# Writing out a step loop, and transposing tokens by DMA instead of TensorE and ScalarE, in a graph and mixture-of-experts kernel

### What is the reference?

```python
# shapes: x [128 graphs, 128 nodes, 256] f32, adj [128, 128], Wr [256, 8],
#         W1 [8, 256, 1024], W2 [8, 1024, 256]
def _layernorm(x, axis=-1, eps=1e-05):
    m = jnp.mean(x, axis=axis, keepdims=True)
    v = jnp.var(x, axis=axis, keepdims=True)
    return (x - m) / jnp.sqrt(v + eps)

def _L0_gnn_ref(x, W1, W2, b):              # called with W1 = W2 = adj
    A = jnp.einsum('od,bdn->bon', W1, x)
    C = jnp.einsum('od,bdn->bon', W2, x) + b[None, :, None]
    pre = A[:, :, None, :] + (C - A)[:, :, :, None]
    return jnp.max(jax.nn.relu(pre), axis=-1)

def _moe(x, Wr, br, W1, b1, W2, b2):
    E, K, CAPF = (8, 2, 1.25)
    xf = x.reshape(-1, d)
    logits = xf @ Wr + br
    probs = jax.nn.softmax(logits, axis=-1)
    topk_p, topk_i = jax.lax.top_k(probs, K)
    topk_w = topk_p / (jnp.sum(topk_p, axis=-1, keepdims=True) + 1e-09)
    cap = max(1, int(math.ceil(CAPF * float(N * K) / float(E))))
    # place of each token in its expert's buffer, in order; what exceeds cap is dropped
    ...
    expert_in = jnp.zeros((E * cap, d), xf.dtype).at[slot_safe].set(xf[tok], mode='drop').reshape(E, cap, d)
    h = jax.nn.gelu(jnp.einsum('ecd,edf->ecf', expert_in, W1) + b1[:, None, :], approximate=False)
    expert_out = (jnp.einsum('ecf,efd->ecd', h, W2) + b2[:, None, :]).reshape(E * cap, d)
    contrib = expert_out[jnp.where(keep, slot, 0)]
    return jnp.zeros((N, d), xf.dtype).at[tok].add(contrib * w_norm[:, None])

x = x + _L0_gnn_ref(_layernorm(x), adj, adj, gnn_b)
x = x + _moe(_layernorm(x), Wr, br, W1, b1, W2, b2)
```

### What was edited?

Every step is written out on every engine, in place of the loop over steps 24 to 119. The transposes of `rec` by TensorE into PSUM and ScalarE's copy of them to `xta` are left out; instead SyncE issues a transposing DMA from `rec` in SBUF to `xta` in SBUF, in step t for graph t + 1 (and in step 0 for graph 0 as well), as the last issue of the step. `xta` has four buffers instead of two.

```diff
--- before.py
+++ after.py
@@ -93,22 +93,8 @@
 
 def steps(eng, body):
 
-    def run(u0, u1):
-        for u in range(u0, u1):
-            for i in range(UNROLL):
-                if UNROLL * u + i < STEPS:
-                    body(Step(i, u))
-
-    def loop(u0, u1):
-        with eng.Fori(0, u1 - u0) as reg:
-            for i in range(UNROLL):
-                body(Step(i, u0, reg, u1 - u0))
-
-    full = (LAG + 3) // UNROLL + 1
-    drain = GRAPHS // UNROLL
-    run(0, full)
-    loop(full, drain - 1)
-    run(drain - 1, STEPS // UNROLL + 1)
+    for t in range(STEPS):
+        body(Step(t % UNROLL, t // UNROLL))
 
 
 def build(nc, x, adj, gnn_b, Wr, br, W1, b1, W2, b2, out):
@@ -140,7 +126,7 @@
         xin = sb("xin", [P, 8, D], F32)
         xs = sb("xs", [P, 2, D], F32)
         rec = sb("rec", [P, 8, ROW], U16)
-        xta = sb("xta", [P, 2, 4 * P], F16)
+        xta = sb("xta", [P, 4, 4, P], F16)
         stats = sb("stats", [P, 4, 6], F32)
         mv = sb("mv", [P, 4, 2], F32)
         var_eps = sb("var_eps", [P, 2], F32)
@@ -189,7 +175,6 @@
         ps1 = [ctx.enter_context(nc.psum_tensor(f"ps1_{k}", [P, 2 * SLOTS], F32)) for k in range(4)]
 
         psy = ctx.enter_context(nc.psum_tensor("psy", [P, 2, D], F32))
-        ps_xta = ctx.enter_context(nc.psum_tensor("ps_xta", [P, 4 * P], F16))[:]
         psa = ctx.enter_context(nc.psum_tensor("psa", [P, 512], F32))
         ps_lg = psa[:, 0:2 * E]
         ps_gnn = psa[:, 2 * P:2 * P + D]
@@ -202,6 +187,7 @@
         const_in = sem("const_in")
         x_in = [sem(f"x_in{k}") for k in range(4)]
         w_in = [sem(f"w_in{k}") for k in range(4)]
+        xta_in = [sem(f"xta_in{k}") for k in range(4)]
         meta_in = [sem(f"meta_in{k}") for k in range(4)]
         xt_in = [sem(f"xt_in{k}") for k in range(4)]
 
@@ -228,8 +214,6 @@
         xs_done = sem("xs_done")
         rec_hi = sem("rec_hi")
         rec_done = sem("rec_done")
-        xta_psum = sem("xta_psum")
-        xta_done = sem("xta_done")
         gnn_done = sem("gnn_done")
         amax_done = sem("amax_done")
         amax_mid = sem("amax_mid")
@@ -307,6 +291,13 @@
                 tiles = src[:, bass.DynSlice(t0, 2), :] if st.reg is not None else src[:, t0:t0 + 2, :]
                 sp.dma_start(xin[:, 2 * pair:2 * pair + 2, :], tiles).then_inc(x_in[pair], 16)
 
+            def xta_load(st, off):
+                slot = st.slot(off, 4)
+                if st.later(off, 4):
+                    sp.wait_ge(gnn_done, st.val(off, plus=-3))
+                sp.wait_ge(rec_done, st.val(off, plus=1))
+                sp.dma_start_transpose(xta[:, slot], rec[:, st.slot(off, 8), 0:2 * D].bitcast(F16)).then_inc(xta_in[slot], 16)
+
             def w_load(k):
 
                 if k >= 4:
@@ -380,6 +371,10 @@
                     t0 = st.val(1)
                     dst = dst[bass.DynSlice(t0, 1)].rearrange("t p c -> (t p) c") if st.reg is not None else dst[t0]
                     sp.dma_start(dst, src).then_inc(init_out[st.slot(1, 4)], 16)
+                if st.reg is None and st.first == 0:
+                    xta_load(st, 0)
+                if st.at(-1, GRAPHS):
+                    xta_load(st, -1)
                 if st.reg is None and st.first == GRAPHS + 2:
 
                     sp.wait_ge(counts_done, 1)
@@ -493,12 +488,6 @@
             act.activation(b1_col[:], ps1[1][:, 0:E * FC], ACT.Copy).then_inc(act_set, 1)
 
             def body(st):
-
-                if st.at(0, GRAPHS):
-                    act.wait_ge(xta_psum, st.val(0, plus=1))
-                    if st.later(0, 2):
-                        act.wait_ge(gnn_done, st.val(0, plus=-1))
-                    act.activation(xta[:, st.slot(0, 2), :], ps_xta, ACT.Copy).then_inc(xta_done, 1)
 
                 if st.i % GROUP == 0 and st.at(GROUP, GRAPHS):
                     act.wait_ge(diff_done, st.val(GROUP, GROUP, 1, 1))
@@ -946,13 +935,6 @@
                 if st.at(LAG + 1, NF):
                     e_down = load_expert(pe, st, LAG + 1)
 
-                if st.at(0, GRAPHS):
-                    pe.wait_ge(rec_done, st.val(0, plus=1))
-                    for c in range(4):
-                        ins = pe.transpose(ps_xta[:, c * P:(c + 1) * P], rec[:, st.slot(0, 8), c * P:(c + 1) * P].bitcast(F16),
-                                           ident[:])
-                    ins.then_inc(xta_psum, 1)
-
                 off = LAG
                 if st.at(off, NF):
                     slot = st.slot(off, 4)
@@ -976,12 +958,13 @@
 
 
                 if st.at(0, GRAPHS):
-                    pe.wait_ge(xta_done, st.val(0, plus=1))
+                    pe.wait_ge(rec_done, st.val(0, plus=1))
+                    pe.wait_ge(xta_in[st.slot(0, 4)], st.val(0, 4, 16, 16))
                     if st.later(0, 1):
                         pe.wait_ge(amax_done, st.val(0))
                     slot = st.slot(0, 8)
                     products(ps_lg,
-                             [(xta[:, st.slot(0, 2), c * P:(c + 1) * P], wr16[:, c % 2, :]) for c in range(4)])
+                             [(xta[:, st.slot(0, 4), c, :], wr16[:, c % 2, :]) for c in range(4)])
                     hi, lo = (rec[:, slot, k * D:(k + 1) * D].bitcast(F16) for k in range(2))
                     products(ps_gnn, [(adj_t[:, 0], hi), (adj_t[:, 0], lo), (adj_t[:, 1], hi)]).then_inc(gnn_done, 1)
```

### What did one profiled run look like?

How to read it: one execution, slowest core, us unless ns; L and a number is a source line. 1 busy time by engine, 2 the same in 40 slices (tenths; PEclk the granted TensorE clock), 3 DMA queues, 4 the chain that set the end, 5 groups by cost and what they waited for, 6 DMA issues and landing times.

```text
span 1746.7 us, 54499 instructions
## 1 busy us (share of the span) xinstructions
PE 1563.7 (90%) x14695; PEld 1366.3 (78%) x14696; DVE 1199.1 (69%) x4195; ACT 938.3 (54%) x1905; POOL 925.6 (53%) x827
## 2 busy tenths in 40 slices
PE   2116999998999899998999899998999999999996
PEld 1005888787878787887878787887878888888886
DVE  7898777676867677676767677776767776443332
ACT  5554555455555554655546464554555565445552
POOL 5675655454655646554555555554546655533333
PEclk9999999999999999999999999999999999999999
DMA  6554444354545445454445444454545555633332
GB/s 213 167 182 122 94 97 95 82 95 79 94 95 99 93 81 99 87 96 78 97 84 97 89 97 95 85 94 80 97 79 95 100 94 85 126 51 56 52 53 28
DMA packets 281177, 165.12 MB, mean 95 GB/s; under 512 B 192208, under 2 KB 270480, under 8 KB 280720
## 3 DMA queue, kind: packets, MB, share of 16 engines
q0 software_dynamic: 51168, 70.16, 23.2%
q1 hardware_dynamic: 229680, 90.87, 23.0%
HBM read 35.96 MB, written 89.61 MB: 72 GB/s over the span
## 4 chain that ended last, share of the span: by engine, by line
PE 88%; DVE 6%; issue 4%; DMA 1%; POOL 0%; SPq 0%; POOLq 0%; ACT 0%; DVEq 0%
PE ps L896 42%; PE psy L1001 41%; PE psa L896 3%; PE ps_xta L952 2%; DMA records<-rec,dest 1%; DVE xs L580 1%; DVE w_all L841 1%; DVE xin L880 0%; DVE rec L594 0%; DVE r_W L679 0%; DMA b_bc<-in_L_ffn_b 0%; DVE rec L708 0%; DVE s_a L681 0%; DVE rec L707 0%; PE pss L938 0%
## 5 line engine op out<-in xcount | busy, mean ns | idle before, releaser
L460 POOL DMA_INDIRECT out<-res,tok x270 | 457.9, 1696 | 679.2 <-DVE res L834 574.1
L896 PE MATMUL ps<-xt,w_all 128*128 128x256 f16 x6480 | 753.1, 278 | 0.0
L1001 PE MATMUL psy<-w_all,hidden 128*128 x6480 | 729.4, 273 | 1.1 <-DVE res L822 1.1
L896 PEld LDWEIGHTS ps<-xt,w_all 128*128 x6480 | 640.2, 100 | 84.1
L1001 PEld LDWEIGHTS psy<-w_all,hidden 128*128 128x128 f16 x6480 | 632.4, 98 | 75.9 <-issue 1.3
L527 ACT ACTIVATE h<-ps,b_col 128x256 f32<-128x256 f32 x1080 | 435.4, 473 | 278.4 <-PE ps L896 229.5
L852 DVE SCALAR_TENSOR_TENSOR hidden<-h,hidden 128x512 f16<-128x512 f32 x540 | 349.1, 687 | 323.3 <-ACT hidden L542 317.5
L439 POOL DMA_INDIRECT records<-rec,dest x256 | 276.9, 1081 | 86.2 <-issue 79.8
L501 ACT ACTIVATE xta<-ps_xta 128x512 f16<-128x512 f16 x128 | 76.3, 596 | 458.0 <-PE ps_xta L952 458.0
L542 ACT ACTIVATE hidden<-h 128x512 f16<-128x512 f32 x540 | 312.0, 637 | 0.0
L822 DVE SCALAR_TENSOR_TENSOR res<-psy,b_bc 128x512 f32<-128x512 f32 x135 | 93.3, 691 | 84.7 <-PE psy L1001 71.0
(11 more groups left out here) (124 smaller groups left out, 885.8 us busy)
## 6 DMA issues: line engine op xcount, KB each, us to landing
xin<-in_x SPq DMA_DIRECT2D x64, 256.0 KB, 3.0
hidden<-in_L_ffn_W SPq DMA_DIRECT2D x32, 512.0 KB, 4.4
out<-xin SPq DMA_DIRECT2D x128, 128.0 KB
out<-res,tok POOLq DMA_INDIRECT x270
records<-rec,dest POOLq DMA_INDIRECT x256, 3.6
records<-pad_rec SPq DMA_DIRECT2D x18, 132.5 KB, 7.1
xt<-records SPq DMA_TRANSPOSE x135, 3.1
meta<-records SPq DMA_DIRECT2D x135, 9.0 KB
```

Of the source, the lines that this page charges most:

```text
L460: pool.indirect_dma_start(out=out, out_offset=bass.IndirectOffsetOnAxis(ap=tok[:, st.slot(off, 8), h:h + 1], axis=0), in_=res[:, slot, h, ...
L896: ins = pe.matmul(psum, a, b, start=n == 0, stop=n == len(parts) - 1)
L1001: ins = pe.matmul(psy[:, h, :], hidden[:, slot, k, c * SLOTS + h * P:c * SLOTS + (h + 1) * P], w, start=c == 0 and n == 0 and h == 0, stop ...
```

### How fast was the old version?

| | before |
|---|---|
| time, median of 3 | 1744.84 us (1744.6 to 1745.47) |
| profiled execution, its own time | 1748.44 us |
| span of its trace | 1746.7 us |
| PE busy | 1563.7 us (90%), 14695 matmuls |
| DVE busy | 1199.1 us (69%) |
| ACT busy | 938.3 us (54%), of it 76.3 us in 128 copies `xta<-ps_xta` |
| POOL busy | 925.6 us (53%) |
| chain that ended last | PE 88%, DVE 6%, issue 4%, DMA 1% |
| mean granted TensorE clock | 0.982 of full speed |
| DMA | mean 95 GB/s, `xt<-records` lands 3.1 us after its issue (median) |

### What was expected?

TensorE was taken to bound the kernel from step 18 to the end. 1744.8 us - 76 (loop) - 24 (transposes) + 4 (DMA queueing at the start) = 1649 us, range 1630 to 1690 us.

### What happened to the run time?

New time over old: 0.9451, so faster.

The changed kernel takes 1650.01 us (median of 4 runs, 1649.76 to 1650.33) against 1745.15 us before (4 runs on the same chip): a ratio of 0.9451, 95% interval 0.9435 to 0.9467, or 95 us faster. The span of its trace is 1648.0 us, against 1746.7 us before.

A forecast was written before the change was run, and what follows sets the result against it.

The forecast's parts named there:

- A turn of the loop leaves TensorE idle for 48 us in all: At the loop's turns: TensorE idle 4.4 us on average, 11 times, 48.5 us in all, gone with straight code.
- After each turn TensorE runs at a lower clock, 28 us: After each idle gap: up projection 7.80 instead of 5.40 us, transposes 0.40 instead of 0.22; 2.6 us a turn, 28 in all.
- The loop as a whole: All the loop's turns on TensorE: idle time and lower clock, 48 + 28 = 76 us gone once written out.
- The transposes hold TensorE back by 0.22 us in each of 110 steps, 24 us: Steps 18 to 127: transposes delay the up projection by 0.22 us a step; removing them saves 24 us.
- ScalarE's copies: Steps 18 to 127: ScalarE's copy of 0.6 us a step is off the path.
- The first 150 us get 4 us longer, as the DMA queues behind the weight loads: First 150 us: DMA queues behind 512 KB weight loads, logits may come later and hold VectorE back; 4 us added.
- The DMA lands in about 3.1 us, far ahead of its use: New DMA, half the size of the xt load that lands in 3.1 us, issued about 11 us ahead of use.
- The case in which the kernel would have become slower: Transposing DMA takes 12 us, logits wait 1.5 us in each of 128 steps: 1841 us; chance of slower 0.06.

### Why was the prediction right, and which terms were off?

The kernel was forecast at 1649 us (1630 to 1690) and takes 1650.01 us against 1745.15 us. The main cause of the 95 us is the loop: with all steps written out and nothing else changed the kernel took 1674.29 us against 1746.44, so three quarters of the gain come from the 11 jumps back to the start of the loop's body, at each of which TensorE stood idle for 4.4 us and then ran at half clock for a while. The other quarter is the work that left TensorE: with the DMA in place of the transposes and the loop kept (SyncE alone written out) it took 1725.33 us. 72.2 and 21.1 us add up to 93.3 us.

- **"A turn of the loop leaves TensorE idle for 48 us in all": right, and the idle time is the turn's.** The wait was counted as "issue", no engine or DMA being named. With the transposing DMA and the loop kept, the waits for "issue" still came to 46.7 us, now in front of the up projection. With TensorE alone written out they were gone. The page's part on DMA queues shows what a turn adds. The instruction queues of the kernel before, of the one with only TensorE written out, and of the one with all engines written out:

```profile
q8 instruction: 171, 2.80, 0.7%
q14 instruction: 158, 1.29, 0.3%
```

```profile
q8 instruction: 145, 2.38, 0.6%
q14 instruction: 158, 1.29, 0.3%
```

```profile
q8 instruction: 145, 2.38, 0.6%
q14 instruction: 103, 0.84, 0.2%
```

  Packets come first, then MB. Writing out TensorE alone lowers q8 and leaves q14, so q8 has TensorE's code: 26 packets and 0.42 MB less for 11 turns, 2.4 packets of 16 KB a turn. The written-out program is longer and yet loads less, which fits code being loaded anew at each jump back. With turns of 16 steps the count is 156, so 11 more for 4 turns, again 2 to 3 a turn; the idle time was 4.5 us a turn against 4.4, and the whole price 6.5 us against 6.6. The Trainium skill, page "Runtime: NRT & Kernel Launch", section "Instruction fetch mechanics", states that code comes in blocks of 16 KiB loaded ahead in sequence, and that a taken branch out of the blocks at hand has to wait for a load of the target's block. The packets of q8, 16 KB each, agree with it; those of q14 are 8 KB each and not 16, and there the measurement decides.

  How the packets lie in time shows that their transfer is not the whole of the wait. At the turn where TensorE is idle from 596.69 to 601.31 us, q8 has two packets that start in 595.4 to 597.5 us, none in 597.5 to 600.3 us, and one in 600.3 to 601.3 us:

```profile
q8 instruction: 2, 0.03, 9.5%
```

```profile
q8 instruction: 1, 0.02, 5.9%
```

  The first two have landed by 597.49 us, the third is under way from 600.34 to 601.28 us. All 11 turns look like this: the first two have landed 3.0 to 3.9 us before TensorE goes on, and the third ends only after TensorE has started again in 9 of them, so there it cannot be what TensorE waited for. With turns of 16 steps a packet lands 3.1 us before TensorE goes on at each of the 4 turns. So the idle time belongs to the jump back, but no trace here shows what fills the 3 us after the first two packets have landed, and that part of the cause stays open.

- **"After each turn TensorE runs at a lower clock, 28 us": right in kind, a little too large.** The windows of the kernel before, ahead of a turn, and from the turn's first matmuls on (granted clock third from the end):

```profile
590.00:596.00 6.00, 6.00 (x59) 5.14 (x58) 4.56 (x16) 3.10 (x7) 4.78 (x5) 1.00 0.52 94
601.50:606.00 4.50, 4.50 (x25) 3.25 (x24) 2.63 (x8) 3.42 (x5) 0.00 (x0) 0.50 0.62 149
606.00:612.00 6.00, 6.00 (x61) 5.28 (x60) 3.11 (x11) 5.33 (x12) 4.07 (x4) 0.95 0.41 48
```

  The clock is 1.00 (2.4 GHz) before the idle time and 0.50 (1.2 GHz) after it, and 25 matmuls fit into 4.5 us where the changed kernel runs 43 in the same window. The Trainium skill, page "TensorE: Matmul & The Clock Gate", section "Part 1: The HAM clock gate", says that "the default state is throttled, and activity releases the throttle"; this trace agrees: half clock after 4.6 us of idle time, and 1.00 throughout the 300 us window of the changed kernel that has no gap. The forecast took one turn, whose up projection lasted 7.80 us, for all. Over the 10 turns whose records are whole, the up projection lasted from 6.61 to 8.08 us, 7.39 on average:

```profile
311.00 8.08 PE L896 MATMUL ps<-xt,w_all 128*128 128x256 f16 x48
...
505.16 6.61 PE L896 MATMUL ps<-xt,w_all 128*128 128x256 f16 x48
```

  So this term is 11 x (7.39 - 5.40) = 22 us, and 24 with up to 0.2 us a turn for the transposes ahead of it. The loop as a whole was put at 76 us and cost 72.2.

- **"The transposes hold TensorE back by 0.22 us in each of 110 steps, 24 us": right.** A step fell from 11.30 to 11.09 us when the steps were written out already, 0.21 us, times 110 is 23 us; the two traces' spans differ by 1670.4 - 1648.0 = 22.4 us. ScalarE's copies, 76.3 us busy, gave nothing visible beside it, as the forecast had it, though no run left out the copies alone.

- **"The first 150 us get 4 us longer, as the DMA queues behind the weight loads": wrong.** The first up projection starts at 149.92 us, against 151.77 before and 150.29 with the steps written out but no DMA. TensorE does wait 17.3 us for the DMA there, 15.4 of it in three waits that end at 17.15, 24.89 and 31.14 us. But what sets the pace up to step 18 is VectorE's chain of routing, and the time that TensorE waits for the DMA is time that it would have waited for VectorE:

```profile
130.22 0.26 PE L885 MATMUL psa<-wr,xta 128*128 128x16 f16 x4 [0.73 <-DMA xta<-rec]
130.33 0.80 PE L885 MATMUL psa<-rec,adj_t 128*128 128x256 f16 x3
138.94 0.22 PE L897 MATMUL pss<-chosen,before 128*128 128x40 f16 x1 [7.81 <-DVE chosen L657]
```

  A wait of 0.73 us, the last of the six, is followed by one of 7.81 us for VectorE. That this slack takes up the whole 17.3 us is argued from these rows and from the start of the first up projection; no run took the DMA's wait away by itself.

- **"The DMA lands in about 3.1 us, far ahead of its use": too short, and it cost nothing.** It lands in 4.5 us (median), although it moves half as much as the load of `xt`. One of the later issues, with its use:

```profile
573.79 1.26 SPq L299 DMA_TRANSPOSE xta<-rec  x1
...
584.03 0.26 PE L885 MATMUL psa<-wr,xta 128*128 128x16 f16 x4
```

  10.2 us lie between them, in a step where SyncE was late (it had waited 8.8 us for scattered records), so about 5.7 us are to spare. The case in which the kernel would have become slower, a DMA of 12 us for which each step waits, was thus far off.

The near hit has luck in it: the loop and the transposes were put 5 us too high together, which makes the forecast too low, and the start was put 4 us too high (4 us longer against 0.4 us shorter than with the steps written out alone), which makes it too high; the two errors offset each other.

The gain of the written-out steps needs all engines. With TensorE alone written out the kernel took 1699.37 us, 25 us above the fully written-out one. VectorE's own turns, 3.7 us idle each, had been hidden behind TensorE's and came to the surface as waits of TensorE.

### What carries over to other kernels?

Look for "issue" waits at equal distances in time on the engine that bounds the kernel: here they were the turns of a hardware loop, and their price (6.5 us, about 4.4 idle and 2 at half clock) was set by the number of jumps, and was the same with 8 and with 16 steps in a turn. Write out the steps, or lengthen the turn, on every engine at once, since the next engine's turn lies right behind. Here a transposition moved to a DMA at no visible cost, as its input was ready a step ahead: what it gains is only the start-to-start time on the bounding engine (0.22 us a step here), not the busy time of the copies that go with it.

### What did the runs show of the hardware?

- The written-out program runs more distinct code and loads less of it: 145 packets of TensorE's code against 171, 103 against 158 on the other instruction queue. Most of the 55 fewer on the latter go with SyncE's loop: with SyncE alone written out (and the transposing DMA) that queue has 112.
- At each of the 11 turns two 16 KB packets of TensorE's code had landed 3.0 to 3.9 us before TensorE went on; then none was under way for 2.1 to 2.9 us, and the next ended within 0.6 us of the restart.
- The transposing DMA from SBUF to SBUF, 128 rows of 512 fp16 values, added about 540 packets each (69,632 packets in all) and raised the DMA share from 1000 to 1300 us from 0.51, with the steps written out and no such DMA, to 0.59; TensorE did not wait for it after step 18.
- With TensorE alone written out, the matmuls after waits of 2.56 and 2.05 us took 7.08 us for 48, and those after 1.87 us took 5.41 us. After the wait of 2.56 us the granted clock from 406.6 to 410 us was 0.57.
